# Attention of a two-layer kernel: two heads side by side in 64-row stacks, paired maxima, no separate turning bank, values two steps at a time

## The chip, the cores and the metric

One Trainium2 chip, one of its cores. The metric is the device time of one execution in microseconds, the median of several. TensorE is called PE in the profile, its weight loads PEld; VectorE is DVE, ScalarE ACT, GpSimd POOL and SyncE SP.

## What is computed

Two layers on x of shape (2, 2048, 256). In each, x is normalised, attention s and a feed-forward part g are computed from it, and x becomes x + s * silu(g). The change is in the attention, the same code for both layers (the second adds biases and a rotation before it):

```python
Q, K, V = (heads(W_Q), heads(W_K), heads(W_V))        # 16 heads of 16 columns
scores = jnp.einsum('bhqd,bhkd->bhqk', Q, K) / D_HEAD ** 0.5
scores = scores + causal                              # -inf above the diagonal
probs = jax.nn.softmax(scores, axis=-1)
out = jnp.einsum('bhqk,bhkd->bhqd', probs, V)
```

The layer's experts are routed to by an argmax in the first layer and by the two best of eight in the second, so the attention has to be close to float32: Q and K are cut into three bfloat16 parts each, and a score is the sum of six products of parts.

## The kernel before

Queries and keys lie in DRAM as three bfloat16 parts, V in float32. A **unit** is four heads of one batch element: 8 units (`NU`) a layer. A unit has 2048 queries in 4 chunks (`NC`) of 512 columns (`CH`), and 16 blocks of 128 keys. A **group** (c, j) is the scores of chunk c against key block j for the four heads: 40 groups a unit, 28 of them 512 columns wide, and four each of 384, 256 and 128 on the diagonal (`first_col`).

The scores are computed twice. **Maxima**: with queries as rows (`max` steps, line 1754), one matmul of 96 rows (`KR`, six products of parts of 16 rows) for up to 512 keys into one of three banks `psM`; DVE reduces it to the row's maximum (line 1861), on the diagonal with an added mask (line 1866). When a chunk's maxima are there, DVE takes the smallest of the pieces, negated, as two bfloat16 rows (`negate`, line 1870). PE turns them by transposes into the bank `psX` (`lift`, line 1764, two heads a step), and ACT copies them below the queries' stack `qT` as rows 96 and 97; `kT` holds ones there. **Scores**: with keys as rows (`score` steps, line 1774), one matmul of 98 rows a head into one of three banks `psS`, so that the maximum is subtracted already; ACT takes the exp of it into `pr` (line 1841), a ring of 8 buffers, two groups. POOL sets what is above the diagonal to zero (`cut_chunk`, line 1720). **Values** (`value` steps, line 1787): per group four float32 matmuls of 32 columns each into the four quarters of the bank `psV`, V with a column of ones as weights. At a chunk's end ACT copies `psV` (`take`, line 1829), PE turns it into `psX` (`finish`, line 1804), and DVE divides by the row of sums.

The order of all engines is one list of steps, written out by hand in `attention_plan` (line 1532): for each group four scores with maxima between them, then the values of the group before. The maxima run ahead: in unit m the last ones of unit m and, from a point on, the first ones of unit m + 1 (`AHEAD`, `spread`). There are four such lists: `first` (maxima of unit 0's chunk 0, before any score), `head` (unit 0), `body` (units 1 to 6, a hardware loop of three rounds with two units each, `segments`, line 1650) and `tail` (unit 7). An engine takes its steps in that order and waits by counting semaphores: score k waits until the exp of score k - 3 is done (line 1780), a maximum until its bank was reduced, an exp until the values of two groups before are done. SP loads a unit's queries and keys with 12 DMAs (256 KB each) and V with one, from line 1676, when the scores of the unit two before are done. In the second layer POOL also scatters rows for the experts, four tiles behind each diagonal mask of unit 0.

Of the kernel before, what the change touches and what calls it, by code (L numbers as in the profile page):

```python
# [36 lines left out]
P = 128  # L37
# [93 lines left out]
def load_constants(core, T):  # L131
# [3 lines left out]
    T.mask = core.sb("mask", [P, CH], BF16)  # L135
# [4 lines left out]
    with nc.Block() as block:  # L140
# [8 lines left out]
        @block.vector  # L149
        def _(dve):  # L150
            dve.wait_ge(cst_in, 16)
            dve.tensor_copy(T.idb[:, :], T.idf)
            dve.memset(T.mask[:, 0:CH - P], 0.0)
            dve.tensor_copy(T.mask[:, CH - P:CH], T.cst[:, C_MQ:C_MQ + P])
# [1330 lines left out]
def unit_maxima():  # L1485

    return [(c, i4, h, kc) for c in range(NC) for i4 in range(CT) for h in range(HG) for kc in range(c + 1)]


def piece_tiles(c, i4, h, kc):  # L1490

    return min(CT, CT * (c - kc) + i4 + 1)

PIECES = unit_maxima()
NPIECE = len(PIECES)
NSCORE = sum(CT * (c + 1) * HG for c in range(NC))  # L1500
NGROUP = NSCORE // HG
AHEAD = [n for n in range(NPIECE) if sum(piece_tiles(*p) for p in PIECES[:n]) >= HG * 58][0]

RING = 3
PSTRIDE = -(-NPIECE // RING) * RING
piece_count = lambda k: PSTRIDE - NPIECE + 1 if k == NPIECE - 1 else 1
# [12 lines left out]
def maxima_steps(which, lo, hi):  # L1522

    out = []
    for n in range(lo, hi):
        out.append(("max", which) + (n,) + PIECES[n])
        if n + 1 == chunk_end(PIECES[n][0]):
            out.append(("negate", which, PIECES[n][0]))
    return out


def attention_plan(kind):

    if kind == "first":
        return maxima_steps(1, 0, chunk_end(0)) + [("lift", 1, 0, 0), ("lift", 1, 0, 1)]
    scores = [("score", 0, c, j, h) for c in range(NC) for j in range(CT * (c + 1)) for h in range(HG)]
    tiles = [min(CT, CT * (s[2] + 1) - s[3]) for s in scores]
    at = [sum(tiles[:n]) for n in range(NSCORE + 1)]  # L1540
    beside = [[] for _ in scores]

    def spread(steps, lo, hi):

        weight = [piece_tiles(*s[3:]) if s[0] == "max" else 0 if s[0] == "negate" else 1 for s in steps]
        total, gone = sum(weight), 0
        for s, w in zip(steps, weight):
            where = lo + (hi - lo) * gone / total
            slot = max(n for n in range(NSCORE) if at[n] <= where)
            beside[slot].append(s)  # L1550
            if s[0] == "negate":
                beside[slot + 3].append(("lift", s[1], s[2], 0))
                beside[slot + 5].append(("lift", s[1], s[2], 1))
            gone += w

    if kind == "head":

        for c in range(1, NC):
            begin = lambda c: HG * CT * c * (c + 1) // 2
            spread(maxima_steps(0, chunk_end(c - 1), chunk_end(c)), at[begin(c - 1)], at[begin(c) - 6])  # L1560
    else:
        spread(maxima_steps(0, AHEAD, NPIECE), 0, HG * 70)
    if kind != "tail":

        spread(maxima_steps(1, 0, AHEAD), HG * (79 if kind == "head" else 71), HG * 133)


    places = [(), (3,), (1, 3), (1, 3, 3), (0, 1, 2, 3), (0, 1, 2, 3, 3), (0, 0, 1, 2, 3, 3)]
    plan = []
    for n in range(0, NSCORE, HG):  # L1570
        _, _, c, j, _ = scores[n]
        others = [x for b in beside[n:n + HG] for x in b]
        place = places[len(others)] if len(others) < len(places) else \
            [(HG + 1) * k // len(others) for k in range(len(others))]
        for h in range(HG):
            plan.append(scores[n + h])
            plan += [x for x, p in zip(others, place) if p == h]
        if j:
            plan.append(("value", 0, c, j - 1))
        elif c:  # L1580
            plan += [("value", 0, c - 1, CT * c - 1), ("take", 0, c - 1)]
        elif kind != "head":
# [422 lines left out]
```

## Time and profile before

| | us |
|---|---|
| median of 3 runs | 3342.35 (3341.34 to 3347.09) |
| the profiled execution | 3338.79 |
| its span, first to last instruction | 3337.1 |
| first attention, from the first score to the end of the last | 635.0 to 1626.7 |
| second attention | 1999.0 to 3012.9 |

A group of instructions stands on one line with its source line, engine, operation, output and inputs; busy time is what the engine's records cover. Matmuls overlap on PE, and their ends are modelled, so starts tell more than durations. "Idle before" is the time in which the engine had nothing, and what ended it.

### The profile page before, as it was taken

The numbers are of one execution on the slowest core, as the hardware profiler recorded it, in microseconds if no ns is written. First come the engines' busy times: TensorE is split into PE (matmuls) and PEld (weight loads), VectorE is DVE, ScalarE is ACT, GpSimd is POOL, SyncE is SP. The second block draws the span as 40 slices with busy tenths as digits, with TensorE's granted clock in tenths as the row PEclk, the third lists the DMA queues.
The fourth block names the chain that finished last, engine by engine and source line by source line (L and its number), as shares of the span: only waits on it lengthen the run. The fifth ranks groups of instructions, "written<-read, shape, count | busy, mean of one in ns | idle before, by whom it ended". The sixth has DMA issues, their size and how long they took to land. (4 is left out here: it accounts for less than half of the span.)

```text
span 3337.1 us, 56967 instructions
## 1 busy us (share of the span) xinstructions
PE 2732.1 (82%) x15608; PEld 1194.7 (36%) x15609; DVE 2070.2 (62%) x5144; ACT 1745.5 (52%) x3496; POOL 594.5 (18%) x640
## 2 busy tenths in 40 slices
PE   6718999489998998999768628889989999995766
PEld 4406666123332332333344312223333333323544
DVE  6511121387786787787365447767777777754757
ACT  2202222156776766777623314657766667774652
POOL 2430000201001001000324424221011011001226
PEclk9859999599998999999989857989999999998997
DMA  7831101803022022110363352033033023003236
GB/s 254 294 140 40 31 31 33 124 26 45 8 39 46 13 33 46 22 25 1 116 216 111 109 68 46 17 55 45 1 46 46 9 39 45 1 1 98 72 102 213
DMA packets 156681, 226.07 MB, mean 68 GB/s; under 512 B 14112, under 2 KB 128160, under 8 KB 155776
## 3 DMA queue, kind: packets, MB, share of 16 engines
q1 hardware_dynamic: 131408, 165.30, 23.0%
q0 software_dynamic: 15216, 48.12, 4.5%
q10 hardware_dynamic: 9792, 9.44, 0.8%
q8 instruction: 127, 2.08, 0.3%
q14 instruction: 138, 1.13, 0.1%
HBM read 139.05 MB, written 83.76 MB: 67 GB/s over the span
## 5 line engine op out<-in xcount | busy, mean ns | idle before, releaser
L1841 ACT ACTIVATE s_pr<-s_psS 128x512 f32<-128x512 f32 (+3 forms) x2560 | 1192.1, 538 | 622.4 <-PE s_psS L1783 609.1
L1861 DVE TENSOR_REDUCE s_piece<-s_psM 128x1 f32<-128x512 f32 x1536 | 1008.1, 685 | 274.6 <-PE s_psM L1761 270.1
L1761 PE MATMUL s_psM<-s_kT,s_qT 96*128 96x512 bf16 (+3 forms) x2560 | 891.3, 364 | 128.9 <-DMA s_kT<-qk 76.7
L1783 PE MATMUL s_psS<-s_qT,s_kT 98*128 98x512 bf16 (+3 forms) x2560 | 857.2, 358 | 61.6 <-ACT s_pr L1841 37.0
L1800 PE MATMUL s_psV<-s_pr,s_va 128*32 128x512 f32 (+3 forms) x5120 | 615.6, 550 | 38.9 <-POOL s_pr L1720 38.8
L1866 DVE CUSTOM_DVE_ANT_0 s_masked<-s_psM,mask 128x128 bf16<-128x128 f32 (+3 forms) x1024 | 489.4, 486 | 210.8 <-PE s_psM L1761 204.1
L1783 PEld LDWEIGHTS s_psS<-s_qT,s_kT 98*128 98x128 bf16 x2560 | 237.6, 98 | 642.7 <-ACT s_pr L1841 458.7
L1761 PEld LDWEIGHTS s_psM<-s_kT,s_qT 96*128 96x128 bf16 x2560 | 251.0, 99 | 554.2 <-DVE s_piece L1861 192.6
L1720 POOL TENSOR_SCALAR_AFFINE_SELECT s_pr<-s_pr 128x512 f32<-128x512 f32 x256 | 162.3, 635 | 1546.1 <-ACT s_pr L1841 1545.9
L874 DVE TENSOR_TENSOR e_h<-e_psH,e_b 128x1024 f32<-128x1024 f32 x41 | 50.2, 1224 | 224.3 <-PE e_psH L943 159.8
L1827 ACT COPY s_qT<-s_psX 2x1024 bf16<-2x1024 bf16 x128 | 128.5, 1004 | 105.3 <-PE s_psX L1771 102.0
L1800 PEld LDWEIGHTS s_psV<-s_pr,s_va 128*32 128x32 f32 x5120 | 105.1, 109 | 187.6 <-issue 87.7
L517 PE MATMUL a_psQ<-a_xT,a_w 128*128 128x512 f32 x256 | 132.2, 647 | 26.1 <-ACT a_xT L445 26.1
L943 PE MATMUL e_psH<-w,e_xT 128*128 x328 | 151.5, 606 | 0.4 <-issue 0.4
L965 PE MATMUL e_psY<-w,e_hT 128*128 x640 | 148.1, 384 | 3.6 <-issue 3.0
L903 ACT ACTIVATE e_xT<-e_psT,e_gb 128x128 f32<-128x128 f32 x84 | 33.8, 453 | 191.2 <-PE e_psT L934 191.2
L965 PEld LDWEIGHTS e_psY<-w,e_hT 128*128 128x128 f32 x640 | 118.3, 190 | 23.9 <-issue 8.4
L916 ACT ACTIVATE e_hT<-e_psG 128x512 f32<-128x512 f32 x80 | 43.4, 594 | 156.8 <-PE e_psG L957 156.8
L1771 PE MATMUL s_psX<-idb,s_nmp 128*2 128x128 bf16 x1024 | 80.2, 223 | 29.5 <-ACT s_qT L1827 12.6
L405 POOL TENSOR_TENSOR a_sp<-a_rest,a_sp 128x512 bf16<-128x512 f32 x64 | 73.8, 1160 | 149.2 <-ACT a_sp L457 149.2
L1219 PE MATMUL e_psY<-e_w,e_aT 128*128 x432 | 58.3, 274 | 35.2 <-issue 31.9
L452 ACT CAST a_sp<-a_rest 128x512 bf16<-128x512 f32 x32 | 19.8, 618 | 125.2 <-POOL a_rest L415 125.2
(180 smaller groups left out, 2528.9 us busy)
## 6 DMA issues: line engine op xcount, KB each, us to landing
qk<-a_sp SPq DMA_DIRECT2D x64, 384.0 KB, 2.6
s_qT<-qk SPq DMA_DIRECT2D x96, 256.0 KB, 9.4
s_kT<-qk SPq DMA_DIRECT2D x96, 256.0 KB, 18.4
w<-in_w POOLq DMA_DIRECT2D x16, 1024.0 KB, 8.8
e_xs<-sorted SPq DMA_DIRECT2D x79, 128.0 KB, 2.1
result<-e_y ACTq DMA_DIRECT2D x36, 256.0 KB, 2.1
xn<-X SPq DMA_DIRECT2D x16, 512.0 KB, 7.8
v<-a_vs SPq DMA_DIRECT2D x32, 256.0 KB, 3.1
```

The lines of the kernel that those rows point to most:

```text
L517: m = pe.matmul(psQ[n % NQ][:, :], w[:, k, blk * P:blk * P + P], xT[c % 2][:, k, :], start=(k == 0), stop=(k == KD - 1))
L943: m = pe.matmul(psH[:, n * 512:n * 512 + 512], xT[u][:, k, :], w1f[:, bass.ds(e * (KD * F0) + k * F0 + n * 512, 512)], start=(k == 0), sto ...
L965: m = pe.matmul(psY[:, 0:D], hT[:, f * P:f * P + P], w2f[:, bass.ds(e * (FC * D) + f * D, D)], start=(f == 0), stop=(f == FC - 1))
L1720: pool.affine_select(block_, block_, [[0, HG], [1, P]], ALU.is_ge, fill, 0, -1)\
L1761: x = pe.matmul(psM[k % RING][:, 0:w], qT[par][0:KR, h, i * P:i * P + P], kT[par][0:KR, h, kc * CH:kc * CH + w], start=True, stop=True)
L1771: x = pe.transpose(psXb[KR:KR + MR, hh * CH + i4 * P:hh * CH + i4 * P + P], nmp[:, i4, 2 * pair + hh, :], T.idb[:, :])
L1783: x = pe.matmul(dst[:, a:CH], kT[par][0:KR + MR, h, j * P:j * P + P], qT[par][0:KR + MR, h, c * CH + a:c * CH + CH], start=True, stop=True)
L1800: x = pe.matmul(psV[32 * h:32 * h + 32, a:CH], va[par][:, j, h, :], pr[:, (HG * g + h) % NPB, a:CH], start=(j == 0), stop=(j == CT * c + C ...
L1827: act.copy(qT[par][KR:KR + MR, 2 * pair:2 * pair + 2, c * CH:c * CH + CH], psXb[KR:KR + MR, :].rearrange("p (h q) -> p h q", h=2)).then_in ...
L1841: act.activation(pr[:, k % NPB, a:CH], psS[k % RING][:, a:CH], ACT.Exp, scale=float(DH) ** -0.5).then_inc(exped, 1)
L1861: dve.tensor_reduce(piece[:, i4, h, kc:kc + 1], psM[k % RING][:, 0:w], AX.X, ALU.max, negate=True).then_inc(reduced, piece_count(k))
L1866: dve.tensor_tensor_reduce(masked[k % 2][:, 0:w], psM[k % RING][:, 0:w], T.mask[:, CH - w:CH], -1.0, -BIG, ALU.add, ALU.min, piece[:, i4, ...
```

## The change

Line by line, what it does:

- The stacks. `qX`, `kX` hold, for two heads at rows 0 to 63 and 64 to 127, the four products of the two larger parts (`MAIN`, 64 rows); `qY`, `kY` the other two products and the two rows of the maximum (`MINOR`, 34 rows at 0 and 64). A unit is loaded with 24 DMAs of 128 KB in place of 12 of 256 KB.
- Scores: a `scores` step does two heads: an opening matmul of 64 rows each, then a closing one of 34 rows each, into two of the three banks `psS`.
- Maxima: a `max` step does two heads, from the 64-row stacks alone, into one of two pairs of banks. On the diagonal the mask is added by PE, with four matmuls of 128 columns (`half_id`, `half_mask`); DVE reduces both heads in one instruction.
- The maxima's rows are turned for all four heads at once into a bank of the ring `psS`, copied by ACT to `rows`, and put in place by four DMAs on SP's queue, for which PE waits (`lift_in`). `finish` uses a bank pair of `psM`. `psX` is gone.
- Order: two value steps in a row, once per two groups, in the middle; `pr` has 16 buffers. `first` does the maxima of chunks 0 and 1, and the places of the maxima in the lists are others.
- SP loads unit m + 1 when the values of unit m - 1 are done, in front of the DMAs for unit m's rows.

```diff
+RS = 3
+RM = 2
+PAIRS = HG // 2
+NPB = 16
+AHEAD_AT = HG * 75
+PIECES = [(c, i4, p, kc) for c in range(NC) for i4 in range(CT) for p in range(PAIRS) for kc in range(c + 1)]
...
     if kind == "first":
-        return maxima_steps(1, 0, chunk_end(0)) + [("lift", 1, 0, 0), ("lift", 1, 0, 1)]
+        return maxima_steps(1, 0, chunk_end(1)) + [("lift", 1, 0), ("lift", 1, 1)]
...
+            where = lo + (hi - lo) * (gone + w / 2) / total
+            slot = max(n for n in range(NGROUP) if at[n] <= where)
             beside[slot].append(s)
             if s[0] == "negate":
+                middle[min(slot // 2 * 2 + 2 + slot % 2 * 2, NGROUP - 2)].append(("lift",) + s[1:])
...
+        spread(maxima_steps(0, chunk_end(1), chunk_end(2)), 0, HG * 22)
+        spread(maxima_steps(0, chunk_end(2), NPIECE), HG * 22, HG * 60)
     else:
-        spread(maxima_steps(0, AHEAD, NPIECE), 0, HG * 70)
+        spread(maxima_steps(0, AHEAD, NPIECE), 0, HG * 60)
     if kind != "tail":
+        spread(maxima_steps(1, 0, AHEAD), HG * 60, HG * 134)
     plan = []
+    for n in range(0, NGROUP, 2):
+        c, j = halves[n]
+        end = []
+        for v in range(2):
+            others = beside[n + v]
+            cut = (len(others) + 1) // 2
+            plan += [("scores", c, j + v, 0)] + others[:cut] + [("scores", c, j + v, 2)] + others[cut:]
+            if v == 0:
...
+                for w, cc, jj in last:
+                    plan += [("value", w, cc, jj), ("value", w, cc, jj + 1)]
+                    if cc != c or w:
+                        end.append(("take", w, cc))
+                plan += middle[n]
+                if j == 2 and (c or kind != "head"):
+                    plan.append(("finish", 0, c - 1) if c else ("finish", -1, NC - 1))
+        plan += end
...
+        MAIN = ((0, 0), (0, 1), (1, 0), (1, 1))
+        MINOR = ((0, 2), (2, 0))
+        SIDE = (slice(0, 64), slice(64, P))
+        YROWS = len(MINOR) * DH
+        SMALL = (slice(0, YROWS + MR), slice(64, 64 + YROWS + MR))
...
             @block.sync
             def _(sp):
...
+                    if m >= 2:
+                        sp.wait_ge(valued, NGROUP * (m - 1) + 4)
...
+                def lift(plan, n, base):
...
+                        sp.wait_ge(exped, base + slot + plan.fills_s(slot) + RS)
+                        for h in range(HG):
+                            a, row = h % 2, h % 2 * HG + h // 2 * MR
+                            sp.dma_start(qY[m % 2][MAXROW[a]:MAXROW[a] + MR, h // 2, c * CH:c * CH + CH],
+                                         rows[c % 2][row:row + MR, :]).then_inc(lift_in[c % 2], 16)
+                load_unit(0)
+                load_unit(1)
+                lift(first, -1, 0)
+                for m in range(NU):
+                    if 1 <= m < NU - 1:
+                        load_unit(m + 1)
+                    lift(plan_of(m), m, before_s(m))
...
                         if kind == "max":
...
+                            for a in range(2):
+                                x = pe.matmul(bank[a][:, 0:w], qX[par][SIDE[a], p, i * P:i * P + P],
+                                              kX[par][SIDE[a], p, kc * CH:kc * CH + w], start=True, stop=(kc < c))
+                            if kc == c:
+                                for part in range(2):
+                                    for a in range(2):
+                                        x = pe.matmul(bank[a][:, w - P:w], T.half_id[SIDE[a], part, :],
+                                                      T.half_mask[SIDE[a], part, :], start=False, stop=(part == 1))
...
+                        elif kind == "scores":
+                            _, c, j, h0 = step
...
+                            if j == 0 and h0 == 0:
+                                pe.wait_ge(lift_in[c % 2], LIFT * (NC // 2 * m + c // 2 + 2))
...
+                            for opens, side, kk, qq in ((True, SIDE, kX, qX), (False, SMALL, kY, qY)):
+                                for i in range(2):
+                                    k = slot + i
+                                    if opens:
+                                        pe.wait_ge(exped, base_s + k + 1)
+                                    x = pe.matmul(psS[k % RS][:, a:CH], kk[par][side[i], h0 // 2, keys],
+                                                  qq[par][side[i], h0 // 2, queries], start=opens, stop=not opens)
+                                    if not opens:
+                                        x.then_inc(scored, plan.fills_s(k))
...
             @block.scalar
...
                         if kind == "lift":
...
+                            act.copy(rows[c % 2][:, :], psS[slot % RS][:, :].bitcast(BF16)[0:HG * MR, 0:CH])\
+                                .then_inc(exped, plan.fills_s(slot))
...
             @block.vector
...
                         if kind == "max":
...
+                            dve.tensor_reduce(piece[:, i4, 2 * p:2 * p + 2, kc],
+                                              psM[slot % RM][:, :].rearrange("p (a k) -> p a k", a=2)[:, :, 0:w],
+                                              AX.X, ALU.max, negate=True).then_inc(reduced, plan.fills_m(slot))
```

## Rows read from the trace of the kernel before

**Rows 1.** The page of the profiled execution: its span.

```profile
span 3337.1 us, 56967 instructions
```

**Rows 2.** Stretches of a unit: length, engines' busy us (instructions), clock, DMA, GB/s.

```profile
635.00:795.60 160.60, 137.31 (x785) 42.37 (x786) 122.72 (x330) 90.86 (x174) 13.77 (x18) 0.92 0.22 44
795.60:914.20 118.60, 111.23 (x725) 38.12 (x722) 93.01 (x244) 83.71 (x172) 11.07 (x18) 1.00 0.24 32
1522.40:1626.70 104.30, 95.76 (x612) 29.26 (x611) 52.80 (x121) 78.68 (x167) 10.03 (x16) 1.00 0.00 1
1999.00:2175.40 176.40, 146.24 (x784) 44.73 (x784) 123.26 (x330) 90.04 (x173) 65.89 (x73) 0.85 0.18 36
2908.50:3012.90 104.40, 95.85 (x612) 29.34 (x612) 52.81 (x121) 78.76 (x168) 10.06 (x16) 1.00 0.00 1
```

**Rows 3.** Timeline of ACT in the last unit: start, us, what, idle before.

```profile
1600.81 2.06 ACT L1841 ACTIVATE s_pr<-s_psS 128x512 f32<-128x512 f32 x4 [0.33 <-PE s_psS L1783]
1603.21 2.06 ACT L1841 ACTIVATE s_pr<-s_psS 128x512 f32<-128x512 f32 x4 [0.33 <-PE s_psS L1783]
```

**Rows 4.** The same stretch, PE.

```profile
1600.39 0.82 PE L1783 MATMUL s_psS<-s_qT,s_kT 98*128 98x512 bf16 x3
1601.47 0.39 PE L1783 MATMUL s_psS<-s_qT,s_kT 98*128 98x512 bf16 x1 [0.26 <-ACT s_pr L1841]
1601.79 1.06 PE L1800 MATMUL s_psV<-s_pr,s_va 128*32 128x512 f32 x8
1602.78 0.82 PE L1783 MATMUL s_psS<-s_qT,s_kT 98*128 98x512 bf16 x3
```

**Rows 5.** The same stretch, PE's weight loads.

```profile
1600.38 0.33 PEld L1783 LDWEIGHTS s_psS<-s_qT,s_kT 98*128 98x128 bf16 x3 [0.84 <-ACT s_pr L1841]
```

**Rows 6.** Timeline of PE in a middle unit, at a finish.

```profile
1328.21 0.38 PE L1783 MATMUL s_psS<-s_qT,s_kT 98*128 98x512 bf16 x1
1328.43 0.38 PE L1761 MATMUL s_psM<-s_kT,s_qT 96*128 96x512 bf16 x1
1328.74 1.06 PE L1800 MATMUL s_psV<-s_pr,s_va 128*32 128x512 f32 x8
1329.74 0.65 PE L1809 MATMUL s_psX<-cst,s_osb 128*128 128x128 f32 x4
1330.23 0.38 PE L1783 MATMUL s_psS<-s_qT,s_kT 98*128 98x512 bf16 x1
```

**Rows 7.** Groups by line and form: count, busy us, mean ns, idle before.

```profile
L1861 DVE TENSOR_REDUCE s_piece<-s_psM 128x1 f32<-128x512 f32 x1536 | 1008.1, 685 | 274.6 <-PE s_psM L1761 270.1
L1841 ACT ACTIVATE s_pr<-s_psS 128x512 f32<-128x512 f32 x1792 | 948.6, 603 | 413.8 <-PE s_psS L1783 408.6
...
L1800 PE MATMUL s_psV<-s_pr,s_va 128*32 128x512 f32 x3584 | 487.1, 612 | 20.9 <-POOL s_pr L1720 20.8
...
L1841 ACT ACTIVATE s_pr<-s_psS 128x384 f32<-128x384 f32 x256 | 108.7, 495 | 66.9 <-PE s_psS L1783 60.4 <-issue 5.4
...
L1841 ACT ACTIVATE s_pr<-s_psS 128x256 f32<-128x256 f32 x256 | 78.6, 389 | 84.0 <-PE s_psS L1783 82.5
...
L1841 ACT ACTIVATE s_pr<-s_psS 128x128 f32<-128x128 f32 x256 | 56.2, 278 | 57.7 <-PE s_psS L1783 57.6
...
L874 DVE TENSOR_TENSOR e_h<-e_psH,e_b 128x1024 f32<-128x1024 f32 x41 | 50.2, 1224 | 224.3 <-PE e_psH L943 159.8 <-issue 64.5
...
L1832 ACT COPY s_osb<-s_psV 128x512 f32<-128x512 f32 x64 | 37.6, 588 | 21.2 <-PE s_psV L1800 20.4
```

**Rows 8.** Timeline of PE in the other last unit, a turning of maxima.

```profile
2970.03 0.61 PE L1771 MATMUL s_psX<-idb,s_nmp 128*2 128x128 bf16 x8 [0.38 <-DVE s_nmp L1880]
```

**Rows 9.** Timeline of PE at the loop's back edge.

```profile
1036.13 0.61 PE L1783 MATMUL s_psS<-s_qT,s_kT 98*128 98x512 bf16 x1 [4.58 <-issue]
```

**Rows 10.** Timeline of POOL at the start, the copy of unit 1's V.

```profile
652.36 1.04 POOL L1709 COPY s_va<-s_raw 128x1024 f32<-128x1024 f32 x1 [27.06 <-DMA s_raw<-v]
```

**Rows 11.** Groups on POOL in the second phase's first unit: the scatters.

```profile
L796 POOL DMA_INDIRECT sorted<-nf,pos x53 | 51.5, 971 | 14.3 <-issue 14.3
```

More of the change, by code:

```diff
@@ L1536, in attention_plan @@
     if kind == "first":
-        return maxima_steps(1, 0, chunk_end(0)) + [("lift", 1, 0, 0), ("lift", 1, 0, 1)]
[L1538 to L1541, printed above, removed]
+        return maxima_steps(1, 0, chunk_end(1)) + [("lift", 1, 0), ("lift", 1, 1)]
+    halves = [(c, j) for c in range(NC) for j in range(CT * (c + 1))]
@@ L1543, in spread @@
+    width = [HG * min(CT, CT * (c + 1) - j) for c, j in halves]
+    at = [sum(width[:n]) for n in range(NGROUP + 1)]
+    beside = [[] for _ in halves]
+    middle = [[] for _ in halves]
     def spread(steps, lo, hi):
-        weight = [piece_tiles(*s[3:]) if s[0] == "max" else 0 if s[0] == "negate" else 1 for s in steps]
+        weight = [piece_tiles(*s[2:]) if s[0] == "max" else 0 for s in steps]
         total, gone = sum(weight), 0
         for s, w in zip(steps, weight):
-            where = lo + (hi - lo) * gone / total
-            slot = max(n for n in range(NSCORE) if at[n] <= where)
+            where = lo + (hi - lo) * (gone + w / 2) / total
+            slot = max(n for n in range(NGROUP) if at[n] <= where)
@@ L1561, in attention_plan @@
+        spread(maxima_steps(0, chunk_end(2), NPIECE), HG * 22, HG * 60)
     else:
-        spread(maxima_steps(0, AHEAD, NPIECE), 0, HG * 70)
+        spread(maxima_steps(0, AHEAD, NPIECE), 0, HG * 60)
     if kind != "tail":
-        spread(maxima_steps(1, 0, AHEAD), HG * (79 if kind == "head" else 71), HG * 133)
-    places = [(), (3,), (1, 3), (1, 3, 3), (0, 1, 2, 3), (0, 1, 2, 3, 3), (0, 0, 1, 2, 3, 3)]
+        spread(maxima_steps(1, 0, AHEAD), HG * 60, HG * 134)
     plan = []
[L1570 to L1582, printed above, removed]
-            plan += [("value", -1, NC - 1, CT * NC - 1), ("take", -1, NC - 1)]
-        plan += [x for x, p in zip(others, place) if p == HG]
-        if j == 2 and (c or kind != "head"):
-            plan.append(("finish", 0, c - 1) if c else ("finish", -1, NC - 1))
@@ L1607, in attention @@
     first, head, body, tail = (Plan(k) for k in ("first", "head", "body", "tail"))
+    plan_of = lambda m: head if m == 0 else tail if m == NU - 1 else body
+    before_s = lambda m: first.scores + (head.scores + (m - 1) * body.scores if m else 0)
     with ExitStack() as st:
@@ L1638, in attention @@
         max_split = sem("max_split")
+        lift_in = [sem(f"lift_in{i}") for i in range(2)]
         scored = sem("scored")
@@ L1745, in _, with emit @@
             def _(pe):
-                pe.sem_inc(valued, 2)
-                pe.wait_ge(pad_ok, 6)
-                def emit(plan, n, u, bank0, before):
-                    for step, bank in plan.steps:
+                pe.sem_inc(valued, 4)
+                pe.wait_ge(pad_ok, 8)
+                def emit(plan, n, u, base_s, base_m):
+                    for step, slot in plan.steps:
                         kind, which = step[0], step[1]
```

290 lines of the change are left out of this document (141 added, 149 removed).

## The prediction

> **What bounds the kernel now.** The page first: 3337.1 us of span [rows 1] inside an execution of 3338.8 us, 3.6 us under the median of the runs shown (3342.35), so the sum is made against 3338.8 and moved by 3.6 at the end. Next the table by stretch, cut where a unit's first score matmul starts [rows 2]. The two attention phases run from 635.0 to 1626.7 and from 1999.0 to 3012.9, 2006 us together; the change touches nothing else that costs time. Each has a first unit (160.6 and 176.4 us), six middle units (795.6 to 1522.4 is 726.8, 2175.4 to 2908.5 is 733.1: 121.7 each) and a last one (104.3). In the first middle unit PE is busy 111.2 of 118.6 us, DVE 93.0, ACT 83.7 [rows 2]: PE is nearly full, DVE close behind.
>
> Then the timelines of the last unit where no maxima are left, because there the loop between PE and ACT stands bare. A value step leads on to a score (1601.79 to 1602.78, 0.99 us); a score starts at 1600.39 and its exp at 1600.81, 0.43 later; that exp ends 0.60 on, at 1601.41; the fourth score wants its bank and starts at 1601.47, 0.06 later; the next value follows 0.32 after that [rows 3, 4]. 0.43 + 0.60 + 0.06 + 0.32 + 0.99 = 2.40, and 1602.78 - 1600.39 is 2.39: a group of four heads is this chain, not any engine's sum (four exps take 2.06 [rows 3]). With maxima between them the steps cost 0.22 each, the maximum before a value 0.31 (0.09 more than between steps of one kind) [rows 6].
>
> **Part by part. Scores.** Two heads now take four matmuls (two of 64 rows, two of 34) in place of two of 98. The trace shows no matmuls beside each other by rows; by columns it does: 3584 value matmuls of 612 ns fit in 487 us, 4.5 at a time [rows 7]. Bounds for a full pair: 2 x 0.22 if the halves run together, 4 x 0.22 if not; I take the first, the nearest row being those value blocks. (The Trainium skill, "TensorE: Matmul & The Clock Gate", Part 3, gives 3.07 times for four row blocks; an estimate from that is 0.03 to 0.06 us more a pair; no run here shows it yet.)
>
> The banks matter more. Three banks are filled two at a time, so the second opening matmul of a pair waits for the first exp of the pair before. Exp 0.60, release 0.06, and right beside that opening matmul the closing one of the first head can go (other rows, other bank), 0.02 later; 0.42 on, its exp starts: **1.10 us from pair to pair**, above the 0.98 that two exps take ((2.06 - 0.60)/3 x 2 [rows 3]). PE needs 3 x 0.22 of it, so the maxima between pairs are hidden here and their halving earns nothing.
>
> **Values.** Two in a row save one way in and out, but nothing refills the banks meanwhile. From the first exp of the pair ahead: its closing matmul began 0.43 earlier, the second head's follows 0.22 on, then the maximum's second half 0.22, then 0.31: the values start at +0.32. A pass is 1.06 - 0.61 = 0.45 [rows 4], so the second step adds 0.88: 0.99 + 0.88 = 1.87. Opening, closing and exp: 0.22 + 0.43. Sum **2.84 us across the values**.
>
> **A middle unit.** Narrower exps (0.495, 0.389, 0.278 [rows 7]) and shorter matmuls shrink both by the same sum: 1.05 to 0.62 between pairs, 2.73, 2.20 and 1.78 across. A full iteration of two groups: 1.10 x 3 + 2.84 = 6.13. Chunk 0: 0.78 + 1.10 + 1.67 + 0.94, and 0.88 + 0.78 + 2.20 + 0.62 = 4.48; 9.0. Chunk c: 4.75 (0.78 + 1.10 + 1.78 + 1.10), 2c - 1 full ones, 5.87 (1.10 + 1.10 + 2.73 + 0.94) and 4.48: 21.2, 33.5 and 45.8. Together 109.4. On the path besides: four turnings of four transposes ((0.61 - 0.22)/7 = 0.056 each [rows 8]) with a way out, 0.3 each, for eight of eight transposes and two copies now; four finishes at 0.49 [rows 6]; ACT's four copies of the values, 0.59 each [rows 7], half of it in a gap, 1.2; mask matmuls ahead of values, 1.0; the loop's two back edges, 4.6 [rows 9] and about 2 after, shared by six units, 2.1; DVE late, 1.0 (bounds 0 and 5). That is 8.5: 117.9, or **3.8 less, x 12 = -46**.
>
> **DVE.** One reduction of 2 x 512 in place of two: 512 columns take 0.685 and 1024 of another operation 1.224 [rows 7], so 1.22; four in 6.13 us are 4.9 and hidden. If they came late, each would stop PE's scores, up to 0.1 us a pair.
>
> **The start.** Chunk 1's maxima now also precede the first score. By 1.05 ns a column: 16 diagonal pairs (0.42, 0.685, 0.95, 1.22, four of each) 13.1 and 8 full ones 9.8, 22.9 us of DVE from about 623 (unit 0 is in just before unit 1's load, whose 27 us end at 652.4 [rows 10]). Negation 0.7, turning 0.6, copy 0.6: 648. The rows then go by four small DMAs on SP's queue, behind unit 1's load, so they land after 652.4: first score at 653.5, 18.5 later than 635.0. Ends: 649 if they overtake, 660 if each takes several us. In the middle units the unit's load (27 us, issued some 2.5 us into it) is in front of chunk 2's rows too; needed at 9 + 21 + 4 = 34, they come at 30 to 33: hidden by a hair (all of PE's work is queued behind that wait). POOL's fills of the ones rows, as many bytes as before, lie beside unit 0's load, the new constants beside the first load of the kernel: nothing.
>
> **First units.** Chunk 2's maxima (16 full, 8 diagonal pairs: 26, with the negation 27) bind the first seven groups; chunk 3's (24 and 8: 36) the next eleven; the rest is chain, 16.5 + 45.8 + 4: 129 in all, so 782.5 in place of 795.6, **-13**. In the second phase POOL scatters four tiles behind each diagonal mask, (51.5 + 14.3)/53 x 4 = 5.0 and 0.64 [rows 11]; a chunk's last two values wait for three of these, 5 us each chunk: 149, **-9**.
>
> **Last units.** Where no maxima are left the old loop ran at 2.40 a group; the new one stays at 6.13 - 0.22 for two. 109.4 + 5 - 2.4 + 0.8 = 112.8 against 104.3: **+17** for both.
>
> Sum: -46 - 13 - 9 + 17 = -51: 3287.8, with 3.6 **3291 us**.
>
> **Rivals.** (1) *The halves in step.* If the closing matmul of the first head goes only after the second head's opening matmul, the loop has 0.21 more (1.31), saved again at the values, where both halves end together. Per unit 44 x 0.21 + 16 x 0.1 - 20 x 0.15 = +7.8; 16 units +125, the DVE-bound halves of the first units taking back some 10: about **3405**, slower. The point is 1.17 us from pair to pair. For it: nothing here shows rows in two phases at once. Against: the value blocks start within 1.06 us as eight, so blocks are not held for each other.
> (2) *No overlap by rows.* A unit has 136 blocks of 128 columns for each of four heads, 0.055 us each, 30 us a pass. PE then needs 60 us for scores in two passes, 30 for maxima, 7 for masks, 34 for values, 3 besides, 134, with the back edges and late DVE 138 a unit: 16 more x 12, last units +20, start and first units -10: **3545**.
> (3) *ACT alone binds*: 0.98 a pair. 44 x 0.12 x 16 = 85 less: **3205**. It needs banks released before the exp's end; [rows 3, 4] show 0.06 after it.
> (4) *The rows late in the queue*: 2 to 8 us at chunk 2 of 14 units if the load takes longer in twice as many, half as large DMAs: **3320 to 3400**.
> (5) The Trainium skill, same page and part, states that a weight load overlaps a running matmul only in other rows. Here three loads of the same 98 rows lie within 0.33 us [rows 5], beside matmuls that take 0.82 [rows 4]: the trace disagrees. By that rule the second closing matmul would come 0.1 later at 20 value crossings: +32, 3322.
>
> PE's clock is granted in full (1.00, so 2.4 GHz) in the last units, where PE's steps already fill only 4 x 0.22 + 0.9 = 1.78 of 2.39 us [rows 2, 4]; I count no loss.
>
> **Chances and range.** Forecast case 0.60 (3235 to 3350 by the bounds of DVE and start; 0.51 of it faster, 0.04 the same, 0.05 slower), (1) 0.14, (2) 0.08, (3) 0.10, (4) 0.06 (0.01 same), (5) 0.02 (faster). A measurement of this kernel tells 0.2% (6.7 us) from no change. Faster 0.63, same 0.05, slower 0.32. Leaving out (2), most of (3) and the ends: 3225 to 3410.
>
> **What would show it.** Full iterations of 6.1 us, exps of first heads 1.10 apart, values twice 0.9 with ACT idle some 1.3 beside them; the closing matmul of the first head starting with the opening one of the second; first scores 18 us later; first units near 129, last ones near 113. 1.31 between pairs means (1), PE always busy (2), PE waiting for DMA ahead of a chunk (4). A granted clock well under 1 in middle units would make all sums too small.

## The result, and the profile after

The changed kernel takes 3400.2 us against 3341.9, a ratio of 1.0174 (95% interval 1.0149 to 1.0198): 1.7% slower, where the forecast was 3291, 1.5% faster. The profiled execution took 3402.6 us, 3400.9 of it span. Stretches cut where a unit's first opening matmul starts, as in [rows 2]; columns: length, busy us of PE, its weight loads, DVE, ACT and POOL (instructions), granted clock of PE, DMA share, GB/s. First units, one middle unit, last units, then the six middle units of either phase:

```profile
648.78:793.84 145.06, 120.14 (x1014) 40.38 (x1015) 108.75 (x121) 79.59 (x167) 9.55 (x15) 0.90 0.06 18
793.84:915.92 122.08, 103.39 (x960) 40.70 (x961) 86.63 (x100) 80.20 (x169) 11.09 (x17) 1.00 0.22 32
1538.68:1659.08 120.40, 105.20 (x766) 31.10 (x766) 39.71 (x47) 78.68 (x165) 10.19 (x16) 0.90 0.00 1
2043.59:2204.88 161.29, 128.70 (x1015) 42.36 (x1015) 108.98 (x121) 79.64 (x167) 61.32 (x68) 0.83 0.07 23
2955.84:3075.30 119.46, 104.42 (x766) 30.72 (x766) 39.72 (x47) 78.68 (x165) 10.19 (x16) 0.90 0.00 1
793.84:1538.68 744.84, 632.45 (x5760) 247.58 (x5761) 519.66 (x600) 481.31 (x1009) 66.80 (x102) 0.98 0.21 31
2204.88:2955.84 750.96, 634.41 (x5761) 248.31 (x5761) 520.93 (x600) 481.40 (x1009) 77.65 (x114) 0.97 0.19 32
```

The change did what it says: in the full-clock middle unit PE is busy 103.4 us in place of 111.2, DVE 86.6 in place of 93.0 [rows 2]. Yet first units take 145 and 161 us (forecast 129 and 149), middle ones 124.6 (117.9), last ones 120 (112.8). And the clock of the last units, 1.00 before [rows 2], is 0.90.

What that means stands in the timeline of PE in a last unit (start, length, what, idle before and who ended it), and in the stretches between its steps:

```profile
1620.62 0.39 PE L1829 MATMUL s_psS<-s_qX,s_kX 64*128 64x512 bf16 x1 [0.21 <-ACT s_pr L1890]
1620.62 0.60 PE L1829 MATMUL s_psS<-s_qY,s_kY 34*128 34x512 bf16 x2
...
1622.41 3.38 PE L1847 MATMUL s_psV<-s_pr,s_va 128*32 128x512 f32 x16
1625.73 0.39 PE L1829 MATMUL s_psS<-s_qX,s_kX 64*128 64x512 bf16 x2
1625.95 0.38 PE L1829 MATMUL s_psS<-s_qY,s_kY 34*128 34x512 bf16 x2
...
1627.02 0.39 PE L1829 MATMUL s_psS<-s_qX,s_kX 64*128 64x512 bf16 x1 [0.47 <-ACT s_pr L1890]
1627.02 0.60 PE L1829 MATMUL s_psS<-s_qY,s_kY 34*128 34x512 bf16 x2
...
1628.11 0.39 PE L1829 MATMUL s_psS<-s_qX,s_kX 64*128 64x512 bf16 x1 [0.21 <-ACT s_pr L1890]
...
1629.72 1.92 PE L1847 MATMUL s_psV<-s_pr,s_va 128*32 128x512 f32 x16
1631.58 0.39 PE L1829 MATMUL s_psS<-s_qX,s_kX 64*128 64x512 bf16 x2
```

```profile
1618.68:1622.41 3.73, 2.84 (x15) 0.52 (x12) 0.08 (x1) 3.53 (x7) 0.00 (x0) 0.94 0.00 0
1622.41:1625.73 3.32, 3.32 (x18) 0.60 (x18) 0.00 (x0) 0.81 (x2) 0.00 (x0) 0.55 0.00 0
1625.73:1629.72 3.99, 3.10 (x20) 0.72 (x16) 0.00 (x0) 3.35 (x7) 0.00 (x0) 1.00 0.00 0
1629.72:1631.58 1.86, 1.86 (x18) 0.42 (x18) 0.00 (x0) 0.99 (x2) 0.00 (x0) 1.00 0.00 0
```

The second loop, 1625.73 to 1631.58, runs at 2.4 GHz and is the forecast: 5.85 us (forecast 6.13 - 0.22 = 5.91), openings of second heads 1.09 apart (1627.02, 1628.11; forecast 1.10), the closing matmul of the first head starting with the opening one of the second. In the loop before it the same two value steps take 3.32 us in place of 1.86, since PE's clock is granted at 0.55 there, that is mostly at 1.2 GHz, and at 1625.73 the next pair starts late by that. What PE did before the fall: two groups' scores alone, 2.84 us busy out of 3.73. (The loop at full clock was busy for much the same share, 3.10 of 3.99, so these two stretches alone do not say why the clock fell; e1 and e2 ask that.)

To tell the clock from the order, each unit is cut into twenty iterations (two groups, eight opening matmuls, or eight scores before), and for each of the twenty places the median is taken over those of the 12 middle units in which the clock is granted in full throughout that iteration. Their sum is a unit "at full clock". It leaves out the back edges of the hardware loop (four of the twelve units have one), and where the fifth iteration is seldom at full clock it rests on few units: one in e6, four in e1, e7, e8 and e13. The kernel before ran again beside each set of experiments: 3342.0 us beside e1 to e4, 3352.8 beside e6 to e8, 3343.2 beside e9 to e12 and 3340.8 beside e13; ratios are to that run, and kernels of different sets are better compared by their ratios than by their medians. Worked out from the traces so, for all kernels of the study (us):

```
kernel                     first units   middle, mean  at full clock  last units     median
before                     160.6 176.4      121.7         117.3       104.3 104.3   (3341.9)
changed                    145.1 161.3      124.6         120.4       120.4 119.5    3400.2
e1  one value step         133.3 160.0      124.2         118.1       108.4 107.1    3359.0
e2  more PE work at end    146.8 161.1      124.8         120.4       112.3 112.3    3386.3
e3  short reductions       120.8 144.3      120.4         116.6       114.5 121.3    3306.7
e4  no masks in maxima     144.8 162.8      125.6         119.4       116.9 119.4    3406.0
e6  e1, step cut           135.3 160.6      121.5         114.2        99.6 101.2    3324.7
e7  e6, laid by time       132.1 162.6      121.1         115.1       100.4 100.4    3312.9
e8  e1, laid by time       131.6 159.1      126.0         120.3       109.9 108.5    3378.1
e9  e6, POOL's copy later  137.5 164.6      117.4         114.2        99.7 101.1    3274.9
e10 e7, POOL's copy later  129.9 163.0      117.8         114.1       102.0 100.4    3267.3
e11 POOL's copy later      145.4 160.9      124.2         120.4       114.8 114.8    3387.9
e12 e10, shared by count   130.4 155.8      115.6         112.2       100.5  98.9    3241.9
e13 e8, shared by count    130.6 159.9      122.5         116.7       106.7 106.7    3333.2
```

Mean less full clock is 4.3 us before and 4.2 after. That is not half clock alone: in the changed kernel PE also idles at the back edges ("issue" below, 7.1 us in the six middle units of the first phase, 1.2 a unit) and waits for POOL's masks (3.8 us there, 9.5 in the second phase, 1.1 a unit). Half clock can take at most the share of the clock that was not granted: 0.02 x 744.8 + 0.03 x 751.0 us over twelve units, 3.1 a unit; in the kernel before, by the lines below, 3.0 (estimates). The kernel before lost it too:

```profile
795.57:1522.40 726.83, 675.92 (x4324) 230.54 (x4320) 559.60 (x1464) 503.16 (x1032) 66.85 (x103) 0.98 0.22 32
2175.41:2908.53 733.12, 682.87 (x4324) 232.08 (x4321) 560.97 (x1464) 504.46 (x1032) 73.77 (x111) 0.97 0.23 32
```

PE's waits in the changed kernel's six middle units, first phase (total us, times, longest):

```profile
PE s_psS L1829 <- issue: 7.1, 2, 3.7
PE s_psV L1847 <- POOL s_pr L1757: 3.8, 3, 1.6
```

### The profile page after: what moved, and what is told of

Its sections match the earlier page's. It is cut to its first block and busy times, and to the rows that moved or that the text cites. A ratio compares the mean times of both kernels' runs of the same rounds, so it can differ in the third digit from the quotient of the medians.

```text
span 3400.9 us, 59727 instructions
## 1 busy us (share of the span) xinstructions
PE 2635.5 (77%) x19430; PEld 1233.4 (36%) x19449; DVE 1967.1 (58%) x2846; ACT 1679.0 (49%) x3432; POOL 595.2 (18%) x644
## 5 line engine op out<-in xcount | busy, mean ns | idle before, releaser
L1907 DVE TENSOR_REDUCE s_piece<-s_psM 128x2 f32<-128x1024 f32 (+3 forms) x1280 | 1311.3, 1062 | 526.3 <-PE s_psM L1799 269.1
L1829 PE MATMUL s_psS<-s_qX,s_kX 64*128 64x512 bf16 (+3 forms) x2560 | 762.6, 360 | 234.0 <-ACT s_pr L1890 179.9
L1799 PE MATMUL s_psM<-s_kX,s_qX 64*128 64x512 bf16 (+3 forms) x2560 | 587.4, 364 | 150.3 <-DVE s_piece L1907 81.8
L1829 PE MATMUL s_psS<-s_qY,s_kY 34*128 34x512 bf16 (+3 forms) x2560 | 628.9, 358 | 0.0
L1847 PE MATMUL s_psV<-s_pr,s_va 128*32 128x512 f32 (+3 forms) x5120 | 578.3, 572 | 25.1 <-POOL s_pr L1757 24.7
L1829 PEld LDWEIGHTS s_psS<-s_qX,s_kX 64*128 64x128 bf16 x2560 | 207.9, 94 | 740.2 <-ACT s_pr L1890 520.2
L1799 PEld LDWEIGHTS s_psM<-s_kX,s_qX 64*128 64x128 bf16 x2560 | 181.2, 96 | 341.7 <-DVE s_piece L1907 205.9
L1804 PE MATMUL s_psM<-half_mask,half_id 64*128 64x128 bf16 x2048 | 193.9, 226 | 0.0
L1804 PEld LDWEIGHTS s_psM<-half_mask,half_id 64*128 64x128 bf16 x2048 | 129.5, 99 | 53.7 <-issue 7.0
L1829 PEld LDWEIGHTS s_psS<-s_qY,s_kY 34*128 34x128 bf16 x2560 | 135.5, 95 | 2.8 <-issue 1.7
```

What stands on the lines that cost most here:

```text
L1799: x = pe.matmul(bank[a][:, 0:w], qX[par][SIDE[a], p, i * P:i * P + P], kX[par][SIDE[a], p, kc * CH:kc * CH + w], start=True, stop=(kc < c))
L1804: x = pe.matmul(bank[a][:, w - P:w], T.half_id[SIDE[a], part, :], T.half_mask[SIDE[a], part, :], start=False, stop=(part == 1))
L1829: x = pe.matmul(psS[k % RS][:, a:CH], kk[par][side[i], h0 // 2, keys], qq[par][side[i], h0 // 2, queries], start=opens, stop=not opens)
L1847: x = pe.matmul(psV[32 * h:32 * h + 32, a:CH], va[par][:, j, h, :], pr[:, (HG * g + h) % NPB, a:CH], start=(j == 0), stop=(j == CT * c + C ...
L1907: dve.tensor_reduce(piece[:, i4, 2 * p:2 * p + 2, kc], psM[slot % RM][:, :].rearrange("p (a k) -> p a k", a=2)[:, :, 0:w], AX.X, ALU.max, ...
```

## The experiments

**e1: one value step in each group.** Stacks and paired maxima stay.

```
-  for w, cc, jj in last:                      # v == 0 only
-      plan += [("value", w, cc, jj), ("value", w, cc, jj + 1)]
+  if j + v:                                   # v == 0 and v == 1
+      plan.append(("value", 0, c, j + v - 1))
+  ...                                         # a chunk's first group: the last value step of the chunk before
```

> The stacks and paired maxima of the change stay; one value step follows each group of four heads, as in the kernel before, instead of two after every second group. In the changed kernel's last units a full iteration of two groups takes 5.85 us at granted clock 1.00 (the forecast said 5.9) but 6.7 to 7.8 where the clock is granted at half during the two value steps. Theory A (the clock falls because 3.2 us of bare score loop, where PE idles over a third of the time, come together, and the two value steps then run at half speed): with one value step in each group PE is evenly busy, the granted clock of the last units rises from 0.90 to 0.98 or more, an iteration is 2 x (1.08 + 1.72) = 5.6, the last units come to 101 to 105 us from 120, and the middle units, now 124.6, to 117 to 121: 3290 to 3335 us. Theory B (the clock falls because scores side by side leave PE idle, whatever the order): clock 0.88 to 0.93 in the last units as now, 116 to 121 us, total 3380 to 3410. Theory C (the halves in step, 1.31 from pair to pair): no change of the pair spacing, 3395 or more.

Measured: 3359.0 us, ratio to before 1.0045 (1.0029 to 1.0061). The two last units:

```profile
1527.42:1635.84 108.42, 94.50 (x764) 26.03 (x761) 40.26 (x47) 78.66 (x164) 10.15 (x16) 0.98 0.01 1
2925.22:3032.31 107.09, 92.97 (x764) 25.91 (x761) 40.27 (x47) 78.66 (x164) 10.15 (x16) 1.00 0.00 1
```

The clock of the last units is 0.98 and 1.00, a full iteration 5.65 us. So in the last units theory A holds for the clock and B falls (the units are 2 to 3 us above A's range, at nearly full clock); C has been out since the timeline above. But the middle units stay at 124.2: at full clock they are 2.3 shorter, and their mean lies 6.1 above that instead of 4.2, most of the difference in the fifth iteration (8.5 us), where PE waits for POOL (14.1 us in the six units of the first phase). A's total is missed by 24 us; e9 shows that wait's cause in the kernel with the cut value step. Two value steps in a row cost 41 of the 58 us; stacks, paired maxima and their new places with one step cost the other 17 (3359 against 3342).

**e2: more work for PE where it idles.**

```
+  elif kind == "fill":                        # last unit, behind each pair, no maxima left
+      for a in range(2):
+          pe.matmul(psM[a][:, CH:2 * CH], qX[par][SIDE[a], 0, 0:P], kX[par][SIDE[a], 0, 0:CH],
+                    start=True, stop=True)
...
```

> Nothing of the change is undone; in the last unit of each phase, once no maxima are left, each pair of heads is followed by two more matmuls of 64 rows and 512 columns whose results nobody reads (0.22 us of PE in a gap of 0.4). Theories A and B (the loss in the last units is the clock, which falls when PE does little): granted clock up from 0.90 to 0.98 or more, last units 104 to 108 us instead of 120 and 119.5, total 24 to 32 us less than the changed kernel's: 3368 to 3378. Rival (the last units are longer by their loop, not by the clock): the added matmuls give nothing or cost, last units 120 or more, total 3398 or more.

Measured: 3386.3 us, ratio 1.0131 (1.0104 to 1.0158). The two last units:

```profile
1541.80:1654.14 112.34, 99.81 (x852) 33.68 (x852) 39.69 (x47) 78.67 (x165) 10.15 (x16) 1.00 0.01 1
2952.64:3064.99 112.35, 99.82 (x852) 33.69 (x852) 39.69 (x47) 78.67 (x165) 10.16 (x16) 1.00 0.00 1
```

86 matmuls more in each, and they are 8.1 and 7.1 us shorter, at clock 1.00 throughout. The middle units, where nothing was added, are the same at full clock to 0.01 us. So the clock it is. The range of 104 to 108 was too low, in part because an added pair stands ahead of each double value step: 6.07 for an iteration in place of 5.85, 0.22 in some 11 of them. Without that a last unit at full clock is about 112.3 - 2.4 = 110, still 2 above the range, and half clock cost it 10 (estimate).

**e3: reductions on DVE that are never late.**

```
-  w = P * piece_tiles(c, i4, p, kc) // 2
+  w = 64                                      # on DVE alone
```

> The changed kernel with reductions on DVE that read only the first 64 columns of each bank (so the row maxima are of part of the keys; left out is the rest of the reduction): DVE is never late, PE's work is the same. Theory D (maxima that come late hold PE in the middle units): iterations that now take 7.5 to 8.1 us (the tenth and the sixteenth of a unit) fall to 6.6 or less, middle units at full clock go from 120.4 to 116 to 118, first units from 145 and 161 to 122 to 135, total 3310 to 3345. Rival (DVE hides behind the loop and only the clock costs): middle units 123 to 125, total 3365 to 3395 by the first units alone.

Measured: 3306.7 us, ratio 0.9904 (0.9868 to 0.9939). At full clock the middle units fall from 120.4 to 116.6: late maxima cost 3.8 us a unit. PE's waits in the six middle units of the first phase (total us, times, longest), the changed kernel and e3:

```profile
PE s_psS L1829 <- ACT s_pr L1890: 71.9, 252, 0.6
PE s_psM L1799 <- DVE s_piece L1907: 19.3, 66, 0.5
```

```profile
PE s_psS L1829 <- ACT s_pr L1890: 78.3, 278, 0.6
...
PE s_psM L1799 <- DVE s_piece L1907: 1.0, 6, 0.2
```

19.3 us in six units is 3.2 each, 66 times under 0.5: close maxima fill the ring of two, and PE, which issues in order, holds the scores and values behind. The tenth iteration fell from 8.1 to 7.1 (6.6 expected), the sixteenth from 7.5 to 6.4. First units: 120.8 and 144.3, 24 and 17 us shorter. Not all of that is lateness: e3 takes away most of DVE's reduction work, by which the forecast held these units to be bound, and their clock is 0.95 and 0.90 in place of 0.90 and 0.83.

**e4: less work for PE.**

```
-  if kc == c:
-      for part in range(2):
-          for a in range(2):
-              x = pe.matmul(bank[a][:, w - P:w], T.half_id[...], T.half_mask[...], ...)
...
```

> The changed kernel without the small matmuls that lay the mask over the diagonal tile before a maximum (left out is that mask in the maxima, not in the probabilities): 64 x 16 pairs of matmuls less. If they cost what the forecast gave them, 1.0 us a unit: 3380 to 3390. If they are on the path wherever narrow maxima stand (some 0.25 us for each of 32 in a unit, half of it exposed): 4 us a unit, 3325 to 3345. Theories A and B add that with less PE work the clock is granted less, which eats part of the gain: granted clock in the middle units below the present 0.97, total 3370 to 3400.

Measured: 3406.0 us, ratio 1.0191 (1.0135 to 1.0247): nothing gained. At full clock a middle unit is 119.4, 1.0 less, the price that the forecast gave these matmuls; but its mean is 125.6, and the clock is granted less:

```profile
792.41:1548.54 756.13, 629.12 (x4992) 218.55 (x4993) 518.14 (x600) 481.27 (x1009) 66.23 (x102) 0.96 0.21 31
2210.99:2962.53 751.54, 624.09 (x4993) 218.13 (x4993) 519.56 (x600) 481.52 (x1009) 77.14 (x114) 0.96 0.20 32
```

768 matmuls less in six units and a clock of 0.96 in place of 0.98 and 0.97. That the clock fell for want of these matmuls fits theories A and B; one profile does not show it. The second account, 4 us on the path, is out.

**e6, e7, e8: the loop, and where maxima stand.** e6 is e1 with a value step cut by columns:

```
+  early = [("value", 0, c, j + v - 1, 0)] if 1 < j + v <= CT * c else []
-  plan += [("scores", c, j + v, 0)] + others[:cut] + [("scores", c, j + v, 2)] + others[cut:]
+  plan += [("scores", c, j + v, 0)] + early + others[:cut] + [("scores", c, j + v, 2)] + others[cut:]
+  if early:
+      plan.append(("value", 0, c, j + v - 1, 1))
...
```

> As with one value step in each group, and that step is cut by columns: its first 256 columns go between the two pairs of the next group, the rest behind them (only where the step waits for no mask of the diagonal and opens no sum: 21 of 40 groups). Theory E (the loop from exp through three score banks and back, not PE's sum, sets the time; from the first to the second pair PE idles 0.4 of 1.08 us): half a value step, 0.44 us, goes into that gap; a full iteration of two groups falls from 5.65 to 4.8 to 5.0 in the last units and by 0.5 to 0.9 in the middle units, 8 us a unit or less where DVE is the next bound: 3220 to 3300 us. Theory F (PE and the maxima behind it are the bound in the middle units, the order of the values does not matter): middle units within 2 us of 124, only the last units shorter, 3330 to 3365.

Measured: 3324.7 us, ratio 0.9919 (0.9897 to 0.9942). PE in a last unit, one group of four heads:

```profile
1585.97 0.39 PE L1826 MATMUL s_psS<-s_qX,s_kX 64*128 64x512 bf16 x2
1586.19 0.38 PE L1826 MATMUL s_psS<-s_qY,s_kY 34*128 34x512 bf16 x2
1586.50 0.64 PE L1848 MATMUL s_psV<-s_pr,s_va 128*32 128x256 f32 x8
1587.08 0.57 PE L1826 MATMUL s_psS<-s_qX,s_kX 64*128 64x512 bf16 x2
1587.30 0.56 PE L1826 MATMUL s_psS<-s_qY,s_kY 34*128 34x512 bf16 x2
1587.79 0.64 PE L1848 MATMUL s_psV<-s_pr,s_va 128*32 128x256 f32 x8
1588.37 0.39 PE L1826 MATMUL s_psS<-s_qX,s_kX 64*128 64x512 bf16 x2
```

2.40 a group, no idle ahead of any step: an iteration is 4.80 as theory E said, exactly what the old loop took [rows 3], and the last units, at 99.6 and 101.2, undercut the old 104.3. F falls, by little in the mean of the middle units (121.5, where it had 122 or more), more clearly at full clock (114.2 against 118.1 in e1). The total is 25 us above E's range. Where the middle units lose it is plain from PE's waits in the first phase:

```profile
PE s_psM L1796 <- DVE s_piece L1909: 30.4, 54, 0.7
PE s_psS L1826 <- ACT s_pr L1892: 24.4, 80, 0.6
PE s_psV L1848 <- POOL s_pr L1754: 18.4, 6, 4.8
```

Once a unit PE waits 3.1 us for POOL: its fifth iteration takes 9.6 us on average (5.4 in the last units), wait and half clock behind it together.

e7 lays the maxima by time (0.147 us + 0.1345 a tile on DVE, 1.10 and 1.75 us for a full group's halves) on top of e6, e8 on top of e1:

```
-  weight = [piece_tiles(*s[2:]) if s[0] == "max" else 0 for s in steps]
+  weight = [0.147 + 0.1345 * piece_tiles(*s[2:]) if s[0] == "max" else 0.6 for s in steps]
+  ...                                         # into 80 half groups instead of 40 groups
```

> The cut value step as before, and the maxima are laid beside the pairs by time (0.147 us and 0.1345 for each tile of 128 columns on DVE; 1.08 and 1.75 us for the two halves of a full group) instead of by tiles alone. Theory D (maxima that stand close together come late by DVE and hold PE): on top of the cut value step, iterations with close maxima lose 0.5 to 1.3 us, 2 to 4 us a unit: 30 to 60 us less than the cut value step alone. Rival (DVE's sum binds once the loop is shorter): within 15 us of it.

> One value step in each group, uncut, and the maxima laid by time as just described. Theory D: the tenth iteration of a middle unit falls from 7.6 to 6.5, the sixteenth from 7.1 to 6.4, the middle units at full clock from 118.1 to 115 to 117, and 3359 becomes 3315 to 3345. Rival (what is late is not the spacing): 3350 to 3365.

Measured: e7 3312.9 us, ratio 0.9870 (0.9835 to 0.9906), 12 less than e6, as its rival had it; e8 3378.1, ratio 1.0074 (1.0052 to 1.0095), 19 more than e1 by the medians, 10 by the ratios. Theory D as put falls: e8's tenth iteration came down to 6.9, but the sixteenth stayed at 7.1 and the fourth, eighth, ninth and fourteenth rose to 7.15, 7.1, 6.6 and 7.0. In its plan the wide maxima had moved behind the second pair, ahead of the value step, where PE has no gap.

**e9 to e12: POOL's queue, and maxima shared by count.** POOL's copy of the next unit's values goes behind chunk 1's masks (in e9 on e6, in e10 on e7, in e11 on the changed kernel); e12 is e10 with a group's maxima shared out between its halves:

```
   cut_chunk(m, 0)
+  cut_chunk(m, 1)
   if 1 <= m < NU - 1:
       stage(m + 1)
-  for c in range(1, NC):
+  for c in range(2, NC):
```

```
-  cut = len(beside[2 * (n + v)])
+  cut = (len(others) + 1) // 2
```

> The kernel with the cut value step, and on POOL the copy of the next unit's values goes behind chunk 1's masks instead of ahead of them. In the kernel with the cut value step that copy waits for the end of the unit's load, chunk 1's masks wait behind it, and PE waits 3.1 us for them in each middle unit, with the clock at half behind the wait: its fifth iteration takes 9.6 us against 5.4 in the last units. Theory G (that queue): fifth iteration 5.4 to 6.2, 12 middle units 3.4 to 4.2 us shorter, 41 to 50 us less than 3325: 3272 to 3288. Rival (the clock falls behind chunk 1's narrow groups whatever the masks do): the wait goes and the half clock stays, 8 of the iteration, 3303 to 3315.

> The cut value step with the maxima laid by time, and POOL's copy behind chunk 1's masks. Its fifth iteration now takes 8.9 us; theory G: 5.6 to 6.3, 30 to 40 us less than 3313: 3272 to 3285. Rival as for the kernel without the laying by time: 3295 to 3308.

> The changed kernel, with nothing undone, and POOL's copy behind chunk 1's masks. In its middle units PE waits 1.6 us once for a mask, and the iteration behind it takes 5.1 us on average against 4.2 at full clock. Theory G: 0.9 to 1.6 us in each of 12 units, 10 to 20 us less than 3400: 3380 to 3390. Rival (the wait is not on the path in the changed kernel, whose values come later): 3395 to 3405.

> As the kernel laid by time with POOL's copy moved, but a group's maxima are shared out between its two halves by count, so that two wide ones never stand together behind the second pair. Theory D: the fifteenth and sixteenth iterations (5.6 and 7.6 laid by time) come to 12.5 together instead of 13.2 and the tenth to 6.6, 1 us a unit: 3255 to 3275. Rival (the spacing within a group does not matter, as laying by time alone made the uncut kernel slower): 3275 to 3290.

Measured: e9 3274.9 us, ratio 0.9791 (0.9774 to 0.9807); e10 3267.3, 0.9769 (0.9752 to 0.9785); e11 3387.9, 1.0144 (1.0119 to 1.0168); e12 3241.9, 0.9702 (0.9686 to 0.9718).

Theory G holds in e9: PE's waits for POOL are gone from the middle units of the first phase, the fifth iteration is 5.7, and the total is 50 us lower by the medians, 43 by the ratios; in the second phase two waits, 4.3 us, stay. It holds in e10 too: the fifth iteration is 6.2, the total 5 us below its range. POOL's copy waits for the end of a unit's load, and what stands behind it on POOL waits too; with the slower order of the change it was nearly hidden (PE's waits for POOL's masks come to 3.8 and 9.5 us in its six middle units of either phase). e11 shows that: its total fits G, its middle units do not, for they fell by 0.45 us each, 5 together. The rest lies in the last units, 114.8 in place of 120, where nothing in the program was changed: clock 0.96 there in place of 0.90.

e12's own account was half right: its total is 13 us below its range, but not where it looked. Fifteenth and sixteenth iterations take 13.0 together (12.5 expected, 13.2 in e10), and the tenth rose from 6.8 to 7.0 (6.6 expected); the fourth, ninth and fifteenth gained 0.7, 0.5 and 0.2, a unit 2 us at full clock. The result is below the kernels before and after the change, with DVE's waits down to 17.7 from 30.4 us in e9:

```profile
783.13:1473.14 690.01, 631.60 (x6774) 225.55 (x6770) 522.93 (x600) 481.27 (x1008) 67.08 (x103) 0.99 0.22 34
1473.14:1573.60 100.46, 94.64 (x932) 28.79 (x928) 39.84 (x47) 78.68 (x164) 10.19 (x16) 0.98 0.01 2
```

```profile
PE s_psM L1800 <- DVE s_piece L1913: 17.7, 36, 0.7
```

**e13: the same sharing, on the uncut step of e8.**

> One value step in each group, uncut, POOL's queue as in the change, maxima laid by time as in the kernel that came to 3378, but shared out between a group's two halves by count. Theory H (what costs is a wide maximum behind the second pair, where PE has no gap, and two of them together most): the fourth, eighth, ninth and fourteenth iterations, 0.2 to 0.3 us longer by the laying by time, come back to 6.7 to 7.1, 6.8, 6.3 and 6.75 or less, and the middle units at full clock from 120.3 to 116.5 to 118: 3335 to 3352 us, better than the 3359 without any laying by time. Rival (laying by time is what costs in the uncut kernel, since DVE's sum and not the place binds): 3360 to 3380.

Measured: 3333.2 us, ratio 0.9975 (0.9956 to 0.9994). 116.7 at full clock, fourth, eighth and ninth iterations 6.76, 6.75 and 6.03, the fourteenth unmoved at 6.98. Theory H holds in three of the four places: where the maxima stand within a group is worth 3.6 us of a middle unit at full clock between e8 and e13, 43 in twelve (the whole kernel: 45 us by the medians, 33 by the ratios). The total is 2 us below H's range. With this alone, and one value step in a group, the stacks are no slower than the kernel before, and not by much faster.

## Why the prediction was wrong

Against 3287.8 the profiled execution took 114.8 us more. By stretch, measured less forecast: starts -4.7 and -6.3, first units +16.1 and +12.3, middle units +37.4 and +43.6, last units +7.6 and +6.7, the rest +1.4: 114.1.

- **The first step that failed: "I count no loss" of the clock.** It was read where PE's clock stood at 1.00 in the kernel before, in whose last units PE is busy 95.8 of 104.3 us [rows 2]. The change takes just that work away: PE then idles 0.21 to 0.47 us ahead of three of an iteration's four pairs, the clock falls, and the double value step runs at half. That is about 10 us in each last unit (e2); of these 20 the forecast's last units, 2.8 too long at full clock, hide 5.6 by luck. The prediction did name a low clock as a sign of being wrong, but in the middle units. There half clock is no new loss: some 3 us a unit at most, before as after. (The Trainium skill, "TensorE: Matmul & The Clock Gate", section "A second HAM failure mode: psum-queue depth-cycling", tells of a kernel that cycles through PSUM banks, idles briefly between groups of matmuls and so swings between the two clocks. The traces here agree: three score banks in a ring, 0.94 and 0.55 in the two stretches shown. It was not weighed in the prediction.)
- **Unlike compared with unlike.** The 117.9 for a middle unit was built of steps at full clock, with 2.1 for the loop's back edges, and set against a mean of 121.7, in which half clock, back edges and waits for POOL have 4.3. Without back edges and at full clock the kernel before takes 117.3 and the forecast has 117.9 - 2.1 = 115.8: by its own steps the gain was 1.5 us a unit, 18 in twelve. The other 28 of the -46 are what the mean of the kernel before holds beyond the forecast's 2.1. The changed kernel's mean holds 4.2 of the same kind: 12 x 2.1 = 25 of the 81 us lost in the middle units.
- **The second step that failed: "DVE late, 1.0": 3.8** (e3), 12 x 2.8 = 34 of the 81. The range, 0 to 5, holds it; the value taken was too small, since narrow maxima stand close together and wide ones behind the second pair (e13). It is the term with the most weight: with the lateness gone, and with it most of DVE's reduction work, the change is faster than the kernel before (e3, 0.9904).
- **The rest of a middle unit is 1.8 short.** Without late maxima and back edges the forecast has 114.8 and e3 measures 116.6 at full clock: 12 x 1.8 = 22, which closes the 81. No run shows which term of the chain it is.
- **First units: too short by 16 and 12.** DVE has a large part in them, as forecast (24 and 17 us by e3), but its size was wrong. They run at a clock of 0.90 and 0.83, so half clock has a share, at most 14 and 27 us (13 and 26 in the kernel before; estimates as above); the two were not separated.
- **Right:** pairs 1.09 apart (1.10), the two heads' halves together in 0.22 (1625.73 to 1625.95), a full loop 5.85 (5.91), the paired reduction of 1.22 us, mask matmuls 1.0 a unit (e4), last units about 110 at full clock (112.8). The start came 13.8 us later (18.5; 648.8, at the lower end of 649), and PE's wait of 8.6 us for the rows there is the DMA it was put down to.
- **Rivals.** (1) has the time, 3405, and not the mechanism: the halves do not wait for each other (both 1627.02). A total that fits proves no rival. (2) falls by the 0.22, (3) by the 1.09. (4): rows came late in the first units alone (3.0 us at chunk 2 in the first phase, 5.0 in two waits in the second), never in a middle one. (5): second closing matmuls, whose weights go to rows on which the opening matmul of the same head is running, follow the first by 0.22 (a span of 0.60 for two of 0.38), not 0.32; the trace disagrees with the rule of the Trainium skill ("TensorE: Matmul & The Clock Gate", Part 3) here too.

Left open: which loops of scores are followed by half clock (1618.68 to 1622.41 was, 1625.73 to 1629.72, of the same steps, was not), where the 1.8 us of a middle unit lie, and what is left to gain in the first units.

## What to carry to other kernels

Making an engine with a gated clock less busy is no gain by itself: price the loop at either clock, and before setting a sum of steps against a mean, take out of the mean what the sum does not hold: half clock, back edges, waits for another queue. Work for an engine that issues in order belongs where it idles: half a value step between the two pairs was worth 34 to 42 us (e1 to e6, by medians and by ratios), maxima moved out from behind the second pair 33 to 45 (e8 to e13), both with the same work; and of a queue that is overtaken by a faster order, look at what waits for a transfer (POOL's copy, 43 to 50 us, e6 to e9).

## What the runs showed of the hardware

- A closing matmul of one head on rows 0 to 33 and an opening one of the other head on rows 64 to 127 start together (1627.02), and the next step follows 0.22 us later, as after one alone: row halves need not be in step.
- More matmuls made a stretch shorter (e2: 86 more, 120 to 112 us), and fewer did not make the kernel shorter (e4: 768 fewer in six units, 1.0 us a unit less at full clock, 1.0 more in the mean).
- The clock of a stretch whose program is the same differs from kernel to kernel and within one execution: the last units ran at 0.90 in the changed kernel and at 0.96 in e11 (120 and 115 us), and in e3, in its two phases, at 0.96 and 0.89 (lines below). What decides it is not shown. Differences of some 5 us in such a unit can be this and nothing else.

```profile
1487.96:1602.46 114.50, 99.22 (x768) 30.29 (x768) 13.37 (x47) 78.65 (x165) 10.14 (x16) 0.96 0.00 1
2856.22:2977.54 121.32, 106.22 (x769) 31.03 (x769) 13.36 (x47) 78.67 (x165) 10.14 (x16) 0.89 0.00 1
```
